# The last pair of a frequency-domain convolution: DVE makes its last sums, its result gets banks of its own, and the router keeps one bank

## The diff under test

- The third filter's difference and sum, and the last sum of the last pair, are made by DVE, between its last `products` and `moments(2)`; a new semaphore orders them. GpSimd keeps the first two filters of that pair.
- The last pair's inverse transform writes banks 5 and 6 instead of `YB`. Its wait for the third pair's normalisation gives way to one for the last products. On TensorE it stands between `hidden(0)` and `hidden(1)`.
- All four router products use bank 4, so each waits for the relu of the one before it.
- `logits(1)` moves ahead of `hidden(2)`. The order on ScalarE is as before.

```diff
-        HID = [bank[4], bank[5], bank[6], bank[4]]
+        YS = 3 * [YB] + [[bank[5], bank[6]]]
+        HID = bank[4]
...
             sum_filters(7)
-            sum_products(3, (0, 1, 2))
+            sum_products(3, (0, 1))
...
                 elif g == 1:
                     pe.wait_ge(s_xtc, 2)
+                elif g == 2:
+                    pe.wait_ge(s_ln, 2)
                 else:
-                    pe.wait_ge(s_ln, g)
+                    pe.wait_ge(s_prod, 6 * PAIRS)
...
                     for ri in range(2):
-                        mm = pe.matmul(YB[lh], dft[:, 4 + ri, :], specs[g % 2][:, 2 * lh, ri, :], start=(ri == 0), stop=(ri == 1))
+                        mm = pe.matmul(YS[g][lh], dft[:, 4 + ri, :], specs[g % 2][:, 2 * lh, ri, :], start=(ri == 0), stop=(ri == 1))
...
-                elif g == 3:
-                    pe.wait_ge(keep["s_relu"], 1)
+                else:
+                    pe.wait_ge(keep["s_relu"], g)
                 pe.wait_ge(s_xtc, 2 * g + 2)
                 for c in range(2):
-                    mm = pe.matmul(HID[g][0:R1, :], wr1[:, c, :], xT[:, c, g * W2:(g + 1) * W2],
+                    mm = pe.matmul(HID[0:R1, :], wr1[:, c, :], xT[:, c, g * W2:(g + 1) * W2],
...
             convolved(2)
             hidden(0)
+            convolved(3)
             hidden(1)
             transposes(2)
             logits(0)
-            convolved(3)
+            logits(1)
             hidden(2)
-            logits(1)
             logits(2)
             transposes(3)
             hidden(3)
...
             products(3)
+            spec = specs[3 % 2]
+            dve.wait_ge(s_prod, 6 * PAIRS)
+            dve.tensor_tensor(spec[:, 2, 0, :], prod[:, 2, 0, 0, :], prod[:, 2, 0, 1, :], ALU.subtract).then_inc(s_last, 1)
+            dve.tensor_tensor(spec[:, 2, 1, :], prod[:, 2, 1, 0, :], prod[:, 2, 1, 1, :], ALU.add).then_inc(s_last, 1)
+            dve.wait_ge(s_last, 2)
+            dve.wait_ge(s_diff, 6 * PAIRS - 2)
+            dve.tensor_tensor(spec[:, 2], spec[:, 1], spec[:, 2], ALU.add).then_inc(s_spec, 1)
             moments(2)
```

More of the change, by code:

```diff
@@ L169, in front @@
         s_prod, s_diff, s_spec = sem("s_prod"), sem("s_diff"), sem("s_spec")
+        s_last = sem("s_last")
         s_y = sem("s_y")
@@ L345, in normalise @@
                         t = 4 * g + 2 * b + lh
-                        ins = act.activation(hln[:, t, :], YB[lh][:, b * M:(b + 1) * M], ACT.Identity,
+                        ins = act.activation(hln[:, t, :], YS[g][lh][:, b * M:(b + 1) * M], ACT.Identity,
                                              bias=shift[:, t:t + 1], scale=rstd[:, t:t + 1])
@@ L356, in relu @@
                 act.wait_ge(s_r1, g + 1)
-                act.activation(r1T[:, g * W2:(g + 1) * W2], HID[g][0:R1, :], ACT.Relu,
+                act.activation(r1T[:, g * W2:(g + 1) * W2], HID[0:R1, :], ACT.Relu,
                                bias=br1[:, 0:1]).then_inc(keep["s_relu"], 1)
@@ L677, in moments @@
                         t = 4 * g + 2 * b + lh
-                        dve.bn_stats(stats[:, t, :], YB[lh][:, b * M:(b + 1) * M]).then_inc(s_stat, 1)
+                        dve.bn_stats(stats[:, t, :], YS[g][lh][:, b * M:(b + 1) * M]).then_inc(s_stat, 1)
                 dve.wait_ge(s_stat, 4 * g + 4)
```

## The computation

```python
h = edges(x)                                              # (8, 256, 256)
u_f = rfft(h.transpose(0, 2, 1), n=2 * L); k_f = rfft(K, n=2 * L)
y = irfft(u_f * k_f, n=2 * L)[..., :L].transpose(0, 2, 1) + h * D
h = layernorm(h + y)
logits = relu(h @ Wr1 + br1) @ Wr2 + br2                  # router: 64 hidden, 8 experts
h = layernorm(h + moe(h, top2(softmax(logits))) + shared(h))
```

## Where the time went without the edit

| | us |
|---|---|
| median of 3 runs | 479.15 (477.42 to 479.25) |
| profiled execution, its own time | 476.34 |
| profiled execution, its span | 474.5 |
| PE busy in the span | 439.3 (93%) |
| DVE busy | 352.5 (74%) |
| ACT busy | 313.4 (66%) |
| POOL busy | 234.1 (49%) |
| PE busy from 88.0 to 119.3 us | 25.30 of 31.30, granted clock 0.95 |
| PE busy from 160.0 to 474.5 us | 301.96 of 314.50, granted clock 0.99 |

### One profiled run, no edit

One profiled execution on the slowest core, in us unless ns is written; L12 is line 12 of the kernel. 1 busy time (PEld: TensorE's weight loads), 2 busy tenths in 40 slices (PEclk: granted clock), 3 DMA queues, 4 the chain that ended last, 5 costly groups with the idle time before them and its releaser, 6 DMA issues.

```text
span 474.5 us, 9042 instructions
## 1 busy us (share of the span) xinstructions
PE 439.3 (93%) x3414; PEld 399.2 (84%) x3414; DVE 352.5 (74%) x486; ACT 313.4 (66%) x578; POOL 234.1 (49%) x162
## 2 busy tenths in 40 slices
PE   2889999987799999999999999999999999999993
PEld 1766557433799999999999999999999999999993
DVE  4853965730899679788778888878888888767887
ACT  6863223333974478687867868786876878675492
POOL 3021799740000436486967858686785867231000
PEclk9999999998799999999999999999999999999998
DMA  8354421111000497478657757865775777115505
GB/s 285 101 158 145 158 125 44 46 44 44 1 2 2 147 363 278 165 257 305 238 214 258 275 200 242 302 233 207 286 244 200 273 268 259 46 42 179 189 1 177
DMA packets 28209, 83.08 MB, mean 175 GB/s; under 512 B 3509, under 2 KB 18430, under 8 KB 21382
## 3 DMA queue, kind: packets, MB, share of 16 engines
q1 hardware_dynamic: 23990, 71.49, 43.3%
q0 software_dynamic: 3744, 10.23, 5.9%
q10 hardware_dynamic: 432, 0.79, 0.6%
HBM read 72.78 MB, written 9.31 MB: 173 GB/s over the span
## 4 chain that ended last, share of the span: by engine, by line
PE 64%; DVE 7%; issue 1%; ACT 1%; POOL 1%; DVEq 0%; ACTq 0%; POOLq 0%
PE psum L1101 30%; PE psum L1086 25%; PE psum L1079 4%; PE psum L1081 3%; PE psum L1115 2%; DVE h_lo L1200 1%; POOL h_hi L904 1%; DVE hrow L1399 1%; DVE stats L1383 1%; DVE w_lo L1251 1%; DVE w_lo L1176 0%; DVE w_lo L1171 0%; ACT scratch L969 0%; DVE x_split L1186 0%; ACT L1037 0%
## 5 line engine op out<-in xcount | busy, mean ns | idle before, releaser
L1086 PE MATMUL psum<-x_split,w_hi 128*128 128x256 f32 x736 | 120.8, 287 | 6.8 <-DVE w_lo L1251 3.0
L1101 PE MATMUL psum<-w_hi,h_hi 128*128 128x256 f32 x440 | 126.7, 288 | 0.3 <-DVE h_lo L1200 0.3
L1101 PE MATMUL psum<-w_lo,h_hi 128*128 128x256 f32 x440 | 124.5, 283 | 0.0
L1101 PE MATMUL psum<-w_hi,h_lo 128*128 128x256 f32 x440 | 124.5, 283 | 0.0
L1086 PEld LDWEIGHTS psum<-x_split,w_hi 128*128 128x128 f32 x736 | 102.9, 195 | 8.5 <-DVE w_lo L1171 5.0
L910 POOL DMA_INDIRECT xs<-rows_d,sources x39 | 60.1, 1541 | 56.0 <-DVE sources L1348 38.8
L1200 DVE TENSOR_TENSOR h_lo<-scratch,h_hi 128x1024 fp32r<-128x1024 f32 (+1 forms) x64 | 68.2, 1069 | 25.8 <-POOL h_hi L904 19.9
L1101 PEld LDWEIGHTS psum<-w_hi,h_hi 128*128 128x128 f32 x440 | 84.4, 192 | 0.4 <-issue 0.4
L1101 PEld LDWEIGHTS psum<-w_lo,h_hi 128*128 128x128 f32 x440 | 84.5, 192 | 0.0
L1101 PEld LDWEIGHTS psum<-w_hi,h_lo 128*128 128x128 f32 x440 | 84.4, 192 | 0.0
L917 POOL DMA_INDIRECT ys_d<-y,places x39 | 71.0, 1821 | 16.4 <-DVE y L1216 8.2
(11 more groups left out here) (198 smaller groups left out, 754.3 us busy)
## 6 DMA issues: line engine op xcount, KB each, us to landing
raw<-in_W_dram SPq DMA_DIRECT2D x26, 1024.0 KB, 5.3
odd<-in_W_dram SPq DMA_DIRECT2D x26, 1024.0 KB, 5.1
image<-in_x_dram SPq DMA_DIRECT2D x6, 768.0 KB, 7.2
rows_d<-hrow SPq DMA_DIRECT2D x4, 512.0 KB, 2.9
raw<-ys_d SPq DMA_DIRECT2D x8, 256.0 KB, 4.3
odd<-ys_d SPq DMA_DIRECT2D x8, 256.0 KB, 6.4
image<-in_x_dram SPq DMA_DIRECT2D x4, 384.0 KB, 6.6
b_rows<-in_b_dram SPq DMA_DIRECT2D x1, 1152.0 KB
```

Source lines behind the costliest of these rows:

```text
L1086: mm = pe.matmul(to, w[:, wpar, c, i], x_split[:, par, part, c, :], start=(n == 0 and c == 0), stop=(n == 2 and c == 1))
L1101: mm = pe.matmul(RB[:, 0:M] if last and j else G2[par][:, j * M:(j + 1) * M], h[:, par, ic, j * P:(j + 1) * P], w[:, wpar, ic, :], start=( ...
```

## Measured

The kernel now needs 0.6% more time.

| | before | changed |
|---|---|---|
| median, 20 runs each | 477.64 us (477.11 to 479.44) | 480.77 us (478.98 to 483.46) |
| profiled execution, its own time | 476.34 us | 481.78 us |
| its span | 474.5 us | 480.0 us |
| its granted clock over the span | 0.986 | 0.975 |

The ratio of changed to before is 1.006, with a 95% interval of 1.0045 to 1.0076: slower by 2.1 to 3.6 us. The profiled execution of before lies 1.3 us under its median and that of the changed kernel 1.0 us over its own, so their difference of 5.4 us overstates the change. What differs there is looked for in durations and order; its size is taken from the medians.

What follows compares the result with a forecast made beforehand. The prediction took the front stage's chain of short steps to bound the kernel: the third pair's normalise some 2.5 us late, not won back, moves the end by 2.5 us. It forecast 481.8 us, range 479.5 to 484.8.

Steps and rivals of the forecast that it cites:

- DVE's sums cost 2.4 us ahead of the moments, and normalise starts 2.5 us late: Front stage, third pair: moments stand behind three DVE operations of about 2.4 us, so normalise starts some 2.5 us late.
- the wait behind GpSimd that the prediction named: First DVE sum may wait until GpSimd's piece ends; the shift then loses its own such wait of 0.5 us.
- The prediction's prices of 0.64 us for 512 and 1.14 us for 1,024 columns: Nearest durations used to price the three DVE operations ahead of the third pair's moments, about 2.4 us together.
- The last transform did not wait for its sums before: Last inverse transform, kernel before: it stood behind transposes and a router product, not its sums; no size given.
- The new order wins nothing back: still 9.5 us from the third pair's normalise to the third relu: Front-stage chain: normalise to third relu stays about 9.5 us as before, the second router product needing the first relu's bank.
- The eight logits in that sum: Term of the 9.5 us chain, between transposes and router product: "eight logits more than before", 1.95 us.
- The last pair's square root, its input ready, is queued on ScalarE behind the third relu: ScalarE: last pair's deviation, though its moments are ready, waits behind the third relu; the end moves by 2.5 us.
- One chance in three that the idle time costs one more product at half speed, 1.7 us: TensorE idles about 2.5 us near 101 us; an earlier clock fall slows one more product, 1.7 us extra, one in three.
- The moved logits might keep the last product at full speed: Last router product: moving the logits keeps it at full speed, returning 1.7 us and ending near 480.0 us.
- The stated way to no slowdown: Strongest way given: moved logits keep the last router product at full speed, returning 1.7 us, ending near 480.0 us.

## Looking back

### Why the prediction was right, and what it had wrong

The prediction was 481.8 us, slower by 2.65 us on a base of 479.15; measured were 480.77 us, a ratio of 1.006 (1.0045 to 1.0076), 2.9 us. Direction and size were right, and the time was within its range. The base, a median of 3 runs, was 1.5 us too high, as the median over 20 runs is 477.64 us; by the medians the kernel lost 3.1 us instead of 2.65.

The main cause: DVE's three sums put off the third pair's normalise by 2.45 us, and the single router bank hangs the second router product behind the relu that follows this normalise, so that the early last transform cannot make the delay good. With the second router product in a bank of its own, and DVE's sums left in, the kernel took 477.70 us, a ratio of 0.9993 (0.9978 to 1.0007) to before: the whole loss was gone. With the sums back on GpSimd and all else as changed, 1.3 us stayed (1.0027). There the bank was free in time, and what cost was the last transform's new place ahead of the second router product: its second half waited until 100.92 us for GpSimd's last sum. The wait for the bank also leaves TensorE idle for 2.36 us in the changed kernel. An estimate of the shares: with two extra matmuls put into that idle time the changed kernel was at 1.0043, so some 2 us of the 2.9 are the longer chain and 0.8 us the clock. The intervals of the two overlap, so the clock's share is not shown apart. Runs with a like mean clock of 0.982 point the same way for the chain: 478.98 to 480.03 us changed, and 477.13 to 478.57 in a later set of 29 runs of the kernel before.

- **DVE's sums cost 2.4 us ahead of the moments, and normalise starts 2.5 us late.** Right: the sums started at 95.15 us, the moments behind them at 97.96, and normalise started at 100.56 instead of 98.11. The first sum took 1.03 us and the second, of the same size, 0.68; GpSimd's last piece ran until 95.63. This is the wait behind GpSimd that the prediction named; with it the moments stood 2.81 us behind the start of the sums, and the shift, before 0.67 us, took 0.16. The Trainium skill (SBUF — State Buffer, "SBUF: two separate sides") calls the port pair that DVE and GpSimd share an exclusive lock, which a DVE operation with two SBUF inputs also needs beside a GpSimd operation that reads SBUF. By that rule the first sum waits for GpSimd's piece to end, and the trace agrees: 1.03 us with GpSimd active, 0.68 us without. The prediction's prices of 0.64 us for 512 and 1.14 us for 1,024 columns come from the chain of waits, which leaves out what overlaps; in the timeline of the kernel before these two operations took 0.69 and 1.22 us, and the sums without a wait took 0.68 and 1.23.
- **The last transform did not wait for its sums before.** Right: it began at 102.10 us, and GpSimd's sum had ended at 100.47. Making these sums faster could only pay together with the new order.
- **The new order wins nothing back: still 9.5 us from the third pair's normalise to the third relu.** Right at full clock: 9.28 us with TensorE's idle time filled, 10.79 us in the changed kernel's trace, where one router product was slow, and 9.59 before. The eight logits in that sum (1.95 us) are all of them, and not eight more than before: four stood there before (1.06 us). With the second bank it was 6.97 us. The bank is the step that matters here.
- **The last pair's square root, its input ready, is queued on ScalarE behind the third relu.** Right: moments complete at 102.28 us, square root at 111.93. With it and the normalise ahead of that relu the kernel took 477.16 us, 0.9974 of before (0.9951 to 0.9997), though the bank stayed single. In the trace the last router product started 2.04 us sooner; that is about what ScalarE's unchanged order cost. The rest of the 4 us is the clock (median 0.986, with 0.979 for before): runs with a like mean clock of 0.986 were not faster than those of the kernel before (476.81 to 477.81 us, and 476.67 and 476.68 before). So it is not shown that the change has a gain of its own over the kernel before.
- **One chance in three that the idle time costs one more product at half speed, 1.7 us.** This is the step that was sized too small for a single execution. In the changed kernel's trace the third router product took 3.44 us instead of 1.93, the last transposes 1.71 us instead of 1.09 and the last logits 1.87 us instead of 1.06: 2.9 us in all. On average it may have come to about the weight it was given, a third of 1.7 us: two matmuls into the idle time, with no other use, brought the ratio from 1.0060 to 1.0043, 0.8 us, with overlapping intervals. The median granted clock over the 20 runs was 0.979, and so was that of the kernel before over the 29 runs of the later set. How sharp the effect is was seen with DVE's sums alone in the kernel before: 3.72 us idle, then a clock of 0.50 and an inverse transform of 6.39 us instead of 3.70, and 5.7 us lost in all; filled with matmuls, the same kernel lost 1.4 us. The intervals of these two, 1.0096 to 1.0142 and 1.0013 to 1.0046, lie well apart, so here the clock's part is shown. The Trainium skill (TensorE: Matmul & The Clock Gate, "What's actually happening") says that "the default state is throttled, and activity releases the throttle". The trace of the kernel with DVE's sums alone agrees: the granted clock was 0.50 from 103 to 111 us, behind the idle stretch, and 1.00 from 115 us, after steady work.
- **The moved logits might keep the last product at full speed.** The stated way to no slowdown did not come about: in the changed kernel's trace that product took 3.64 us, as before 3.59. It can come about: with the last pair's normalise ahead of the third relu it took 1.90 us.

### What to carry to other kernels

Before work is moved to an engine so that one chain ends sooner, look at what that engine's next instruction feeds: here 2.8 us of sums went ahead of the moments on which everything hung. An early result is worth nothing while a shared buffer, or the order on the next engine, keeps it behind the late one; check each queue down to the consumer, since here a second bank for one product was worth 3 us, and two calls moved on ScalarE 4 us, about half of it by the clock. And cost an idle stretch of TensorE by the matmuls behind it as well as by its length.

### What the runs showed of the hardware that was not expected

- A longer idle time can cost more than itself: with DVE's sums alone in the kernel before, a 2.45 us delay became 5.7 us, and 3.7 us of useless matmuls took 4.3 us of it away.
- The mean granted clock of one kernel differs from run to run, and the time goes with it. Of the 20 runs of the changed kernel, those with a mean clock of 0.982 took 478.98 to 480.03 us, those with 0.972 took 483.09 to 483.46. The Trainium skill (TensorE: Matmul & The Clock Gate, "What's actually happening") says that the number of slow matmuls of one kernel varies from run to run. These runs agree in that their mean clock does.
- Two DVE operations of the same shape took 1.03 and 0.68 us, one beside a running GpSimd operation and one not; on 1,024 columns a third took 1.23 us.
